# Row sums of an adjacency matrix on ScalarE, and the first graph convolution at earlier LSTM steps, in a fused graph network

**Profiler page.** One profiled execution on the slowest core, in us unless ns is written; L12 is line 12 of the kernel. 1 busy time (PEld: TensorE's weight loads), 2 busy tenths in 40 slices (PEclk: granted clock), 3 DMA queues, 4 the chain that ended last, 5 costly groups with the idle time before them and its releaser, 6 DMA issues.

```text
span 712.4 us, 11719 instructions
## 1 busy us (share of the span) xinstructions
PE 672.6 (94%) x3860; PEld 585.6 (82%) x3860; DVE 511.5 (72%) x1241; ACT 325.8 (46%) x715; POOL 80.6 (11%) x64
## 2 busy tenths in 40 slices
PE   7989999799999999999999999999999999999975
PEld 7768888688898889988999899888988988978434
DVE  6867675767478766877677767877687568687675
ACT  5326345434444544543544454453544454532925
POOL 1030021022102030113002300212010002010000
PEclk9999999899999999999999999999999999999997
DMA  8730000000000100000000100010000000002308
GB/s 313 220 77 1 1 1 1 0 1 1 1 0 1 60 1 1 1 31 31 0 0 0 59 0 0 0 59 0 1 2 0 2 1 1 1 1 92 144 0 236
DMA packets 25561, 23.95 MB, mean 34 GB/s; under 512 B 2224, under 2 KB 19504, under 8 KB 25520
## 3 DMA queue, kind: packets, MB, share of 16 engines
q1 hardware_dynamic: 23360, 22.81, 9.8%
q10 hardware_dynamic: 2160, 0.61, 0.4%
HBM read 15.03 MB, written 8.39 MB: 33 GB/s over the span
## 4 chain that ended last, share of the span: by engine, by line
issue 56%; PE 24%; DVE 10%; POOL 5%; ACT 2%; DMA 1%; SPq 0%; POOLq 0%; DVEq 0%; ACTq 0%
PE bank L909 4%; PE bank L911 3%; PE bank L910 3%; PE bank L986 3%; PE bank L971 3%; PE bank L972 3%; POOL norm L347 2%; PE bank L937 2%; POOL rstd L408 2%; DMA xa<-adj_t_dram 1%; ACT cell_tanh L482 1%; DVE rec L693 1%; PE bank L964 1%; DVE cell L682 1%; ACT gate L477 1%
## 5 line engine op out<-in xcount | busy, mean ns | idle before, releaser
L477 ACT ACTIVATE gate<-bank,bias 128x258 f32<-128x258 f32 (+1 forms) x392 | 171.5, 504 | 205.9 <-PE bank L911 205.1
L909 PE MATMUL bank<-state_hi,wih_hi 128*128 128x258 f32 (+1 forms) x392 | 122.4, 312 | 8.7 <-DVE state_lo L590 5.1
L910 PE MATMUL bank<-state_lo,wih_hi 128*128 128x258 f32 (+1 forms) x392 | 118.3, 302 | 0.0
L911 PE MATMUL bank<-state_hi,wih_lo 128*128 128x258 f32 (+1 forms) x392 | 118.2, 302 | 0.0
L971 PE MATMUL bank<-adj_hi,y_hi 128*128 128x512 f32 x256 | 101.5, 397 | 0.4 <-DVE y_hi L588 0.4
L972 PE MATMUL bank<-adj_lo,y_hi 128*128 128x512 f32 x256 | 101.0, 394 | 0.0
L693 DVE TENSOR_TENSOR rec<-gate,cell_tanh 128x258 f32<-128x258 f32 (+1 forms) x104 | 56.2, 540 | 54.5 <-ACT cell_tanh L482 54.5
L909 PEld LDWEIGHTS bank<-state_hi,wih_hi 128*128 128x128 f32 x392 | 74.6, 190 | 13.9 <-DVE state_lo L590 6.0
L482 ACT ACTIVATE cell_tanh<-cell 128x258 f32<-128x258 f32 (+1 forms) x112 | 50.5, 451 | 76.6 <-DVE cell L682 55.7
L910 PEld LDWEIGHTS bank<-state_lo,wih_hi 128*128 128x128 f32 x392 | 74.9, 191 | 2.9 <-issue 0.2
L911 PEld LDWEIGHTS bank<-state_hi,wih_lo 128*128 128x128 f32 x392 | 74.6, 190 | 0.0
(11 more groups left out here) (157 smaller groups left out, 1233.7 us busy)
## 6 DMA issues: line engine op xcount, KB each, us to landing
hidden_scratch<-hb SPq DMA_DIRECT2D x16, 256.0 KB, 2.0
hidden<-hidden_scratch SPq DMA_DIRECT2D x4, 1024.0 KB, 9.0
out_dram<-xa SPq DMA_DIRECT2D x16, 256.0 KB, 3.2
xa<-adj_t_dram SPq DMA_DIRECT2D x7, 512.0 KB, 8.8
xa<-x_dram SPq DMA_DIRECT2D x7, 512.0 KB, 7.2
xa<-x_dram SPq DMA_DIRECT2D x2, 256.0 KB, 3.6
h<-adj_t_dram SPq DMA_DIRECT2D x1, 512.0 KB, 11.2
whh_first_stage<-whh_t_dram SPq DMA_DIRECT2D x2, 256.0 KB, 11.3
```

Source lines behind the costliest of these rows:

```text
L477: act.activation(gate[:, q, st.own], gate_ps[q][:, 0:n], ACT.Tanh if q == CELL else ACT.Sigmoid, bias=bias[:, (st.p - 1) * GATES + q:(st.p ...
L909: pe.matmul(bank, a_hi, b_hi, start=first, stop=False)
L910: pe.matmul(bank, a_hi, b_lo, start=False, stop=False)
L911: return pe.matmul(bank, a_lo, b_hi, start=False, stop=last)
```

**Old kernel.**

- time, median of 3 runs: 714.21 us (713.06 to 714.45)
- the profiled execution's own time: 714.32 us
- its span: 712.4 us
- TensorE busy: 672.6 us (94%)
- VectorE busy: 511.5 us (72%)
- ScalarE busy: 325.8 us (46%)
- GpSimd busy: 80.6 us (11%)
- DMA moved: 23.95 MB, mean 34 GB/s
- granted TensorE clock, mean: 0.987 of full speed

**Task.**

```python
h = relu(layernorm(x))
h = relu(einsum('ts,bsh->bth', adj, h @ Wg0 + bg0))     # first convolution
h = relu(einsum('ts,bsh->bth', adj, h @ Wg1 + bg1))     # second convolution
for p in 1..4:                                          # LSTM over windows of p nodes
    last = lstm_last(Wih[p-1], Whh[p-1], bias[p-1], windows(h, p))
    h = h.at[:, last node of each window].set(last)
x = x + h
f = relu(layernorm(x))
A = adj + eye
deg = A.sum(axis=0) + A.sum(axis=1) - diagonal(A)       # column sums and row sums
A_hat = A * rsqrt(deg)[:, None] * rsqrt(deg)[None, :]
out = batchnorm(relu(batchnorm((A_hat @ f) @ W1.T + b1)) @ W2.T + b2)
return x + out
```

**Modification.** The untransposed adjacency is given to the kernel as a second input and loaded in eight tiles, four behind the weights and four behind the second graph's `x`. ScalarE passes over each tile with an accumulated sum. The row-sum matmuls, the mask and the reduction on VectorE and the tile of ones are removed. In the two filling periods without a `back` and with an LSTM (`early`), the linear layer stands at step 0 and not 1, its source terms at steps 0 and 1 and not 1 and 2, and the first convolution at steps 2, 4, 6, 7 and 8 and not 6, 7 and 8.

```diff
+            def rows(tiles):
+                for n in tiles:
+                    if n == NT - 1:
+                        sp.wait_ge(rows_summed, 1)
+                    sp.dma_start(rows_stage[n], adj_rows[n * P:(n + 1) * P, :]).then_inc(rows_in[n], 16)
+
+            rows(range(EARLY_ROWS))
             sp.wait_ge(adj_lo_ready, NT)
             sp.wait_ge(deg_step, NT)
             for b in range(1, B):
                 sp.dma_start(xa[:, b, :, :],
                              x[b].rearrange("(n p) d -> p n d", p=P)).then_inc(x_second_in if b == 1 else x_rest_in, 16)
+                if b == 1:
+                    rows(range(EARLY_ROWS, NT))
...
+            def sum_rows(tiles):
+                for n in tiles:
+                    act.wait_ge(rows_in[n], 16)
+                    act.activation(rows_stage[n], rows_stage[n], ACT.Identity,
+                                   accum_out=rowsum[:, n:n + 1]).then_inc(rows_summed, 1)
...
-                        if k == 7:
+                        if k == (5 if lstm is not None and back is None else 7):
                             second_features(front, 0)
...
                         if k == 9 and back is None:
                             second_features(front, 1)
+                            if front.loop is None and front.base == 0:
+                                sum_rows(range(5))
                         if k == 11:
                             last_features(front, 0)
+                            if front.loop is None and front.base == 0:
+                                sum_rows(range(5, NT))
...
+                    if early and k < NC:
+                        source(front, 0, k)
-                    if k in (1, 2) and front is not None:
+                    if k in (1, 2) and front is not None and not early:
                         source(front, 0, k - 1)
...
-                    if k in (3, 6) and second:
-                        masked_row_sums(k // 3 - 1)
-                    if k == 6 and second:
+                    if k == 3 and second:
                         degrees()
                     if k == 7 and second:
                         inverse_roots()
-                    if k == 4 and third:
-                        inverse_root_row()
+                    if k in (1, 4) and third:
+                        inverse_root_row(k // 4)
...
-                        if second:
-                            row_sums(0, ALL_TILES)
...
-                    if k == 1:
-                        if back is not None:
-                            normalised_lo(back, 0)
+                    if k == 1 and back is not None:
+                        normalised_lo(back, 0)
+                    if k == (0 if early else 1):
                         if front is not None:
                             linear(front, 0, 0)
                             linear(front, 0, 1)
                     if k == 2 and third:
                         spread_inverse_roots(1)
-                    if k in (2, 4) and second:
-                        row_sums(1, FIRST_TILES if k == 2 else LAST_TILES)
...
+                    if start and k == 6:
+                        first_convolution_hi()
+                        convolution_lo(front, 0, 0)
+                    elif early:
+                        if k == 2:
                             convolution_hi(front, 0, 0)
-                        convolution_lo(front, 0, 0)
-                    if k == 7 and front is not None and not start:
-                        convolution_hi(front, 0, 1)
+                        if k == 4:
+                            convolution_lo(front, 0, 0)
+                        if k in (6, 7):
+                            convolution_hi(front, 0, 1, FIRST_TILES if k == 6 else LAST_TILES)
+                    elif front is not None and not start:
+                        if k == 6:
+                            convolution_hi(front, 0, 0)
+                            convolution_lo(front, 0, 0)
+                        if k == 7:
+                            convolution_hi(front, 0, 1)
                     if k == 8 and front is not None:
                         convolution_lo(front, 0, 1)
```

More of the change, by code:

```diff
@@ L59, in kept @@
         return [r for r in self.runs if all(r % q != e for q, e in later)]
-FIRST_CONSTS, CONSTS, CONSTS_SET = 3, 15, 5
+FIRST_CONSTS, CONSTS, CONSTS_SET = 3, 15, 4
 EARLY_TILES = 4
+EARLY_ROWS = 4
 SPILLED = B // 2
@@ L139, in at_most, with program @@
     return min(value, limit) if isinstance(value, int) else value
-def program(nc, x, adj_t, wg0, wg1, bg0, bg1, wih_t, whh_t, bih_t, bhh_t, w1_t, b1_t, g1_t, be1_t,
+def program(nc, x, adj_t, adj_rows, wg0, wg1, bg0, bg1, wih_t, whh_t, bih_t, bhh_t, w1_t, b1_t, g1_t, be1_t,
             w2_t, b2_t, g2_t, be2_t, ident_in, out):
@@ L192, in program @@
         y_lo = place("y_lo", [P, NT, H], F32R)
+        rows_over_f = nc.alloc_sbuf_tensor_at("rows_over_f", [P, 2, T], F32, offset=at[0])
         f_hi = place("f_hi", [P, NT, D], F32R)
@@ L199, in program @@
         agg_lo = place("agg_lo", [P, T], F32R)
+        rows_more = place("rows_more", [P, T])
         hb = place("hb", [P, 4, CH])
@@ L204, in program @@
         ones = place("ones", [P, P])
-        ones_r = place("ones_r", [P, P], F32R)
         wg = place("wg", [P, 2, H])
@@ L241, in program @@
         w1_stage = hb[:, 3, 0:F]
+        rows_stage = [rows_over_f[:, 0, :], rows_over_f[:, 1, :], rows_more[:, :], spread[:, :], state[:, 0:T]]
+        rows_stage += [gate[:, 2 * q:2 * q + 2, :].rearrange("p q t -> p (q t)")[:, 0:T] for q in range(2)]
+        rows_stage.append(rows_stage[0])
         whh_stage = [whh_first_stage[:, 0:CH], whh_first_stage[:, CH:T], cand[:, 0:CH]]
@@ L275, in program @@
         adj_in = [sem(f"adj_in{n}") for n in range(NT)]
+        rows_in = [sem(f"rows_in{n}") for n in range(NT)]
+        rows_summed = sem("rows_summed")
         first_consts_in = sem("first_consts_in")
@@ L282, in program @@
         w_hi_ready, w_lo_ready = sem("w_hi_ready"), sem("w_lo_ready")
-        deg_step, rowsum_ps, dinv_diag, dinv_ps, dinv_ready = (
-            sem("deg_step"), sem("rowsum_ps"), sem("dinv_diag"), sem("dinv_ps"), sem("dinv_ready"))
+        deg_step, dinv_diag, dinv_ps, dinv_ready = (
+            sem("deg_step"), sem("dinv_diag"), sem("dinv_ps"), sem("dinv_ready"))
         ln_stats, ln_moments, ln_veps, ln_rstd, ln_centred = (
@@ L398, in _ @@
             pool.memset(ones[:, :], 1.0).then_inc(consts_set, 1)
-            pool.memset(ones_r[:, :].bitcast(F32), 1.0).then_inc(consts_set, 1)
             pool.memset(minus_half[:, :], -0.5).then_inc(consts_set, 1)
@@ L419, in stage @@
                 if front is not None and front.loop is None and front.base == 1:
-                    pool.wait_ge(deg_step, NT + 5)
+                    pool.wait_ge(deg_step, NT + 2)
                     pool.tensor_tensor(dinv[:, :], deg[:, 2, :], minus_half[:, :], ALU.pow).then_inc(dinv_diag, 1)
@@ L639, in diagonal @@
                 dve.tensor_reduce(diag[:, :], diag_blocks, AX, ALU.add).then_inc(deg_step, 1)
[L641 to L645, removed]
             def degrees():
-                dve.wait_ge(deg_step, NT + 3)
-                dve.tensor_reduce(rowsum[:, :], tiles, AX, ALU.add).then_inc(deg_step, 1)
-                dve.wait_ge(deg_step, NT + 4)
+                dve.wait_ge(deg_step, NT + 1)
+                dve.wait_ge(rows_summed, NT)
                 dve.tensor_tensor(deg[:, 0, :], colsum[:, :], rowsum[:, :], ALU.add).then_inc(dinv_step, 1)
@@ L659, in inverse_roots, with inverse_root_row @@
                 dve.wait_ge(dinv_diag, 1)
-                dve.wait_ge(deg_step, NT + 5)
+                dve.wait_ge(deg_step, NT + 2)
                 dve.tensor_tensor(tiles, ident[:, :].unsqueeze(1).broadcast_to([P, NT, P]),
                                   dinv[:, :].unsqueeze(2).broadcast_to([P, NT, P]), ALU.mult).then_inc(dinv_step, 1)
[L664 to L667, removed]
+            def inverse_root_row(c):
+                dve.wait_ge(dinv_ps, c + 1)
+                dve.tensor_copy(half(dinv_row, c), acc[c][:, :]).then_inc(dinv_ready, 1)
             def cells(g, k):
@@ L810, in stage @@
                 third = front is not None and front.loop is None and front.base == 2
+                early = front is not None and back is None and not start
                 alone = lstm is None and not start
@@ L996, in bank_free @@
                         wait_past(pe, x1_ready, g.count(NC, c + 1 - 2 * NC))
-                    if g.loop is None and g.base == 1:
-                        pe.wait_ge(deg_step, NT + 2 + c)
+                    if g.loop is None and g.base == 2:
+                        pe.wait_ge(dinv_ready, c + 1)
                 else:
@@ L1067, in hidden @@
                         (agg_hi[:, c * CH:(c + 1) * CH], agg_lo[:, c * CH:(c + 1) * CH])).then_inc(hid_ps, 1)
[L1069 to L1077, removed]
             def spread_inverse_roots(c):
@@ L1087, in stage @@
```

(13 more changed lines are left out.)

**Outcome.** The edit hardly moved the run time (-0.32%).

The changed kernel takes 712.08 us, the kernel before 714.16 us (medians of 13 runs each); the ratio is 0.9968, 95% interval 0.9958 to 0.9979, or about 2.3 us. The forecast was 706.7 us in a range of 702.5 to 711.5. One of the changed kernel's 13 runs took 1638.12 us; the ratio leaves it out, and the median of the other twelve is 712.04 us. The profiled execution of the changed kernel took 710.86 us, 1.2 us less than its median, so its trace is read for stretches and not for the total.

The account below looks back on a forecast made before the run. The prediction took steps 0 to 4 as bound by the chain through ScalarE and VectorE, not TensorE. It summed 714.2 - 5 (second period) - 3 (third) + 0.5 (sums, loads) to about 706.7 us, range 702.5 to 711.5.

Parts of the forecast that it names:

- the convolution in steps 2 to 4 fills some gaps: Third period: the convolution moved to steps 2 to 4 fills some TensorE gaps; part of an estimated 3 us gain.
- That VectorE would bind there: Third period: after the convolution fills some gaps, VectorE's layer norm of the first graph at step 6 binds.
- gain in part from a higher clock: Third period: the estimated 3 us comes partly from a higher TensorE clock, which had fallen to 0.68.
- Row sums off the head of the period: Start of second period: sixteen row-sum matmuls and the wait ahead of them, 45.00 to 48.80, 3.80 us on the path.
- two microseconds given back as VectorE's chain gets longer: Second period: source terms in steps 0 and 1 lengthen VectorE's chain about 1.8 us; some 2 us given back.
- 2 us back from moving half the convolution out from between steps 6 and 7: Second period: four tiles (1.9 us) remain between steps 6 and 7; about 2 of 3.7 us saved come.
- 5 less 0.5: Second period: estimated gain of 5 us, less 0.5 us for ScalarE's sums and the loads.
- The 0.5 us taken off for loads and sums: ScalarE's eight sums and the 4 MB of loads fall mostly into slack; cost 0.5 us.
- The opposite way that was named: TensorE, emptier from 45 to 60 us, loses its clock; sums and loads delay the first period: 717 us; slower 0.04.

**Why the direction was right and the size wrong.**

- **Main cause.** In the third period the moved convolution stands in TensorE's queue ahead of work that is ready, and waits there for VectorE. The change gains 5.4 us up to the end of the second period and loses 3.1 us in the third (2.9 by the ratios to the kernel before; 2.2 in the two profiled executions, 44.72 us from the state transposes to the second linear layer against 42.57). With the third period alone put back to its old order the kernel takes 708.99 us; as changed 712.08; before, 714.16 to 714.39.
- **The failed step: "the convolution in steps 2 to 4 fills some gaps" of the third period, a gain of 3 us.** The third period lost 2 to 3 us in its place. The convolution filled next to none of the gaps: between the state transposes and LSTM step 5 TensorE had waited 0.78 + 1.92 + 1.67 = 4.4 us before; after, it waits 2.58 + 1.25 = 3.8 us, now ahead of the convolution. The convolution needs source terms and a bank that a copy of the inverse roots has to free. VectorE makes the second source and the copy behind the two residuals of an earlier graph, and ends them at 125.44 us in the trace. The second period has no residuals and no inverse roots to copy. The forecast carried its picture over without asking when the convolution's own inputs are ready. The term was also too large by itself: with LSTM step 3 put ahead of the convolution, so that the clock stays up and step 3 does not wait, the period is 0.7 us shorter than before in the trace, and not 3. Behind step 5 TensorE, rid of the convolution there, waits for VectorE's state and recurrent splits (1.30 and 1.54 us the longest; before, the timeline shows no wait between step 5 and the second linear layer). That VectorE would bind there the forecast had said.
- **The queue.** Behind the waiting convolution stands LSTM step 3: it started 16.0 us after the transposes and not 7.1, and VectorE sat idle 4.43 us for its gates. Step 3 was ready earlier: put ahead of the convolution it starts right behind the spread of the inverse roots, 8.8 us after the transposes, without a wait of its own. With that one placement turned round the kernel takes 709.09 us, and VectorE's idle time ahead of step 3's cell is gone. The Trainium skill, "PSUM — Partial Sum Buffer", section "Engine vs sequencer instructions", says that matmuls start and complete in program order; the trace agrees, step 3 starts at 130.85 us, when the convolution's high part is issued.
- **The clock.** In that stretch the granted clock fell to 0.83 over ten microseconds, that is, to the lower of its two levels (1.2 of 2.4 GHz) for a part of it, after TensorE's waits of 2.58 and 1.25 us; the convolution's matmuls took 0.63 us instead of 0.39. With 14 matmuls of no use put into those waits the clock stayed at 1.00, the matmuls took 0.39 us, and step 5 came 1.5 us sooner; the kernel took 710.39 us. With step 3 first, and no such matmuls, step 5 came another 1.28 us sooner, also at full clock. So of the 2.8 us between the changed order and step 3 first about 1.5 are the clock and 1.3 the waiting of step 3 itself; the order of the queue brought on both, since with step 3 first the clock stayed up by itself. By times alone the kernel with the added matmuls and the changed one are not apart; this division rests on one trace of each. The forecast had the third period gain in part from a higher clock. The period did lose its old slow stretch from step 5 on (step 5 alone: 5.30 us before, 2.93 after), and got a new one, at 125.55 us in place of 134.14.
- **The second period came out term by term in the profiled execution.** Row sums off the head of the period: forecast 3.8 us less 0.5 for loads and sums, measured 48.80 to 45.50, 3.3 us. Forecast, two microseconds given back as VectorE's chain gets longer: step 4 leads by 1.5 us, 1.8 given back. Forecast, 2 us back from moving half the convolution out from between steps 6 and 7: step 7 leads by 3.8 us, 2.3 more. Behind step 8 the lead is 5.6 us; forecast, 5 less 0.5. By the times the two periods together are worth 5.4 us.
- **The first period's cost was of the forecast's size, but varies.** The 0.5 us taken off for loads and sums was met in the profiled execution: the second period's start moved from 45.00, where the row sums began, to 45.50. Of the four other kernels with the new sums one starts it at 45.50 too and three at 46.45 to 46.76, with a clock of 0.66 to 0.70 from 10 to 20 us (0.83 in the profile before). TensorE waits 1.04 us, at 29.77, for the last of the small constants; that the four early row tiles delay them in the queues is argued, not tried.
- **The opposite way that was named, a clock lost between 45 and 60 us, did not show in the changed kernel's profile (1.00), but it exists.** With the row sums moved and neither period rearranged the kernel took 712.84 us, a gain of 1.6 us; its trace, of an execution of 714.52 us, has a wait of 2.85 us for the split state and then a clock of 0.57 from 60 to 70 us. With the second period rearranged and the third not, it is 708.99 us: the rearranged second period is what makes the freed time worth something. It too can lose the clock: of four executions profiled with it, two had 0.94 and 0.95 from 50 to 60 us and 0.89 and 0.88 from 60 to 70, and took 1.3 to 1.4 us longer from the period's transposes to the matmuls behind step 8 (35.88 and 36.02 us against 34.59).
- **Open.** Which of VectorE's operations ahead of the convolution (residuals, copy, source) would have to move was not tried; the copy is the last that its first matmul waits for. Nor was it tried to put step 3 first in the second period. The profiled execution was 1.2 us faster than the median. It kept the clock at 1.00 both from 10 to 20 us and from 50 to 70 us. The first alone does not explain it: with step 3 first the clock was 0.83 from 10 to 20 us, and the second period began at the same 45.50, because TensorE waited that much less for the small constants. That a median run loses 1.3 us in the second period, as the two executions above did, is possible and not shown.

**What to carry to other kernels.**

Before work is moved into a gap, look up in the trace when its own inputs are ready. Work that waits for the same slow engine did not fill the gap here, it moved it, and held up the ready work that stood behind it in the queue. Two stages that look alike in the code need two sums: here the stage with more work on VectorE turned the same move from a gain of 3.9 us into a loss of 3.1. Time taken off TensorE ahead of a dependent chain became waiting unless other ready work took its place, and the waiting could cost the clock too. And one profile is one execution: another may lose the clock where this one kept it.

**What was not expected of the hardware.**

- Short waits came before the lower clock: 2.58 and 1.25 us, with two matmuls between them, were followed by matmuls at 0.63 us for 0.39; with the same waits filled by 14 useless matmuls the clock stayed at 1.00 from 120 to 140 us. With step 3 in the second gap alone, and 2.57 us still idle ahead of it, it stayed at 1.00 as well.
- The clock in one and the same stretch of code differs between executions: from 10 to 20 us, where the five kernels with the new sums run the same work, 1.00, 0.83, 0.70, 0.66 and 0.66; from 60 to 70 us, where four of them do, 1.00, 1.00, 0.89 and 0.88.
